# Two attention fronts: casts of the three-way split moved from VectorE to ScalarE and GpSimd, and a bias copy moved ahead of a memset

## The chip, the cores and the metric

The kernel runs on one core of a Trainium2 chip. The metric is the time of one execution on the device, in microseconds (us). A core has five engines with queues of their own: TensorE (PE: matrix products), VectorE (DVE), ScalarE (ACT), GpSimd (POOL), and SyncE (SP), which here only issues DMAs. Engines wait for each other through semaphores. What they work on lies in SBUF (128 partitions) or, for results of TensorE, in PSUM.

## The reference

The program is one pass of 2048 tokens of width 128 through four layers. Each layer is an attention and then a feed-forward block, with a layer norm before each. What matters here is the way into three of the attentions. With x the normalised tokens, layer 0 (banded, with a bias), layer 1 (full) and layer 2 (causal, with SiLU and head norms) compute

```
q, k, v = split(x @ qkv_w + qkv_b)            # layer 0: 16 heads of 8
local   = softmax(mask(q @ k.T / sqrt(8))) @ v # per head, a band of 128 keys

q, k, v = x @ Wq, x @ Wk, x @ Wv              # layer 1: the same, all keys
```

The scores are asked for in fp32, and the kernel forms them from bf16 products: every q and k is written as a sum of three bf16 numbers (parts 1, 2, 3), so that a product of two sums comes close to fp32.

## The kernel before, in words

The kernel is a sequence of stages. Each is a block with one program for each engine; the engines leave a block together, so a stage starts when the slowest engine has finished the one before. Inside a stage the order of each engine's work is the order in which the code stands, and semaphores tie the engines to each other.

`attention_front` is the stage in question. It runs three times: `l0a_front` (layer 0), `l1a_front` (layer 1) and `l2a_front` (layer 2, `head_scales` set). Its steps for layers 0 and 1:

- TensorE projects q and k in four chunks of 512 tokens each, in the order q0, k0, q1, k1, and so on (L1462), into four PSUM banks in turn. ScalarE evicts each chunk into `qT` or `kT`, adding the bias `bqk` (L1502). It waits for `zeroed`, which VectorE signals when the bias is there: in layer 0 by copying `bqk` onto itself (L1552), in layer 1 by a memset (L1547).
- TensorE then projects v (L1470), ScalarE evicts it (L1507), and in layer 0 GpSimd adds the value bias `bvr` to it (L1610), four instructions of 128x512.
- The split is done by VectorE, for each half of 1024 tokens and for q and k: part 1 is a bf16 cast of f (L1423); the rest r is f minus part 1 (L1425); part 2 is a cast of r (L1427); part 3 is r minus part 2 (L1429). `split` begins a half when all four chunks of q and k of that half are evicted. The semaphore `part_step` of a half of q or k counts these four steps.
- SyncE stores each part to DRAM as soon as its step is counted (L1440).
- TensorE picks the rows of head 0 out of the three parts (`pick_rows`, L168), for which it waits until `part_step` of that half is 4; ScalarE evicts them (`fill`, L177). Two PSUM banks `psF` are used in turn. The eight chunks go q, q, k, k of half 0, then the same of half 1.
- `make_picks` on GpSimd builds the selection matrices at the stage's start (L134 to L136), and `set_ones` on VectorE fills `kh` with ones (L126).

After the front comes the attention core, which loads the stored parts back, head by head.

In layer 2 the casts were already on ScalarE, since `head_scales` has a path of its own with other waits.

Of the kernel before, what the change touches and what calls it, by code (L numbers as in the profile page):

```python
# [1381 lines left out]
def attention_front(nc, g, name, first, weights, func=None, spread_queries=False):  # L1382
# [29 lines left out]

    def split(dve):

        for half in range(2):
            dve.wait_ge(qk_ready, NC * (half + 1))
            for step in range(4):
                for which in range(2):
                    sem, f, r, p1, p2, p3 = part_of(which, half)
                    if step:  # L1420
                        dve.wait_ge(sem, step)
                    if step == 0:
                        ins = nc.vector.tensor_copy(p1, f)  # L1423
                    elif step == 1:
                        ins = nc.vector.tensor_tensor(r, f, p1, ALU.subtract)  # L1425
                    elif step == 2:
                        ins = nc.vector.tensor_copy(p2, r)  # L1427
                    else:
                        ins = nc.vector.tensor_tensor(p3, r, p2, ALU.subtract)  # L1429
                    ins.then_inc(sem, 1)  # L1430

    with st.block() as block:
# [63 lines left out]
        def _(act):  # L1496
            act.wait_ge(w_loaded, w_count)
            act.wait_ge(zeroed, 1)
            for n in range(2 * NC):
                c, which = chunk(n)  # L1500
                act.wait_ge(projected, n + 1)
                nc.scalar.activation(qk[which][:, c * CH:(c + 1) * CH], psQ[n % 4][:], func,  # L1502
                                     bias=bqk[:, which:which + 1]).then_inc(qk_ready, 1)

            def value(c, banks):
                act.wait_ge(v_projected, 4 * (c + 1))
                nc.scalar.activation(g.V[:, 4 * c:4 * c + 4, :].rearrange("p a b -> p (a b)"), banks[c % len(banks)][:],  # L1507
                                     func).then_inc(v_ready, 1)

            def cast_first(which, half):  # L1510
                sem, f, r, p1, p2, p3 = part_of(which, half)
                act.wait_ge(scaled, NC * which + 2 * (half + 1))
                nc.scalar.activation(p1, f, ACT.Copy).then_inc(sem, 1)

# [30 lines left out]
        def _(dve):  # L1545
            if not has_bias:
                nc.vector.memset(bqk[:], 0.0).then_inc(zeroed, 1)  # L1547
                first.set_ones()
            else:
                first.set_ones()  # L1550
                dve.wait_ge(w_loaded, w_count)
                nc.vector.tensor_copy(bqk[:], bqk[:]).then_inc(zeroed, 1)  # L1552
            if not head_scales:
                split(dve)
                return
# [11 lines left out]
            def scale(which, half):  # L1567
                for c in range(2 * half, 2 * half + 2):
# [3 lines left out]
                    nc.vector.tensor_tensor(f, f, psQ[n % 4][:], ALU.mult).then_inc(scaled, 1)  # L1572

            def leave_first(which, half):
                sem, f, r, p1, p2, p3 = part_of(which, half)
                dve.wait_ge(sem, 1)
                nc.vector.tensor_tensor(r, f, p1, ALU.subtract).then_inc(sem, 1)

            def leave_second(which, half):
                sem, f, r, p1, p2, p3 = part_of(which, half)  # L1580
                dve.wait_ge(sem, 3)
                nc.vector.tensor_tensor(p3, r, p2, ALU.subtract).then_inc(sem, 1)

# [20 lines left out]
        @block.gpsimd  # L1604
        def _(pool):
            first.make_picks(pool, g)
            for c in range(NC if has_bias else 0):
                pool.wait_ge(v_ready, c + 1)
                v = g.V[:, 4 * c:4 * c + 4, :]
                nc.gpsimd.tensor_tensor(v, v, weights.bvr[:].unsqueeze(1).broadcast_to([P, 4, P]), ALU.add).then_inc(v_biased, 1)  # L1610
# [2784 lines left out]
```

## Time and profile before

| | us |
|---|---|
| three runs | 2612.56, 2603.31, 2613.4 |
| median | 2612.56 |
| profiled execution, its own time | 2607.94 |
| its span, first to last instruction | 2606.2 |
| mean granted TensorE clock | 0.896 |

The span is what the trace covers; the own time contains 1.7 us around it. An engine's busy share is taken over the whole span. Each front is a small stretch of it: `l0a_front` ends where ScalarE evicts its last picked rows at 50.6 us, `l1a_front` at 451.3 us. In rows by time the first number is the start in us from the span's start, the second the duration; an "x" with a number says that so many instructions are merged; what stands in brackets is how long the engine was idle before, and who ended that. The granted clock is a share of TensorE's full speed.

### The profile page before, as it was taken

Reading aid. Unit: us, or ns where it says so; the run is one execution under the profiler, and the core shown is the slowest. Engines: PE = TensorE matmul, PEld = TensorE weight load, DVE = VectorE, ACT = ScalarE, POOL = GpSimd, SP = SyncE. Lnnn points to the kernel's source line nnn. Section 1 sums busy time; section 2 is a strip of 40 time slices with the busy share of each in tenths; the row PEclk is TensorE's granted clock in tenths of the full one; section 3 lists DMA queues with packets and bytes.
Section 4 is the critical chain, followed back from the end, with each engine's and each line's share of the span. In section 5 each row is a group of like instructions: output and inputs, shape, how many; then the busy total and the mean of one; then the engine's idle time right before and its main releaser. Section 6 shows DMA issues by size and latency. Waiting matters only on the chain. (4 is left out here: it accounts for less than half of the span.)

```text
span 2606.2 us, 57526 instructions
## 1 busy us (share of the span) xinstructions
PE 2169.4 (83%) x22021; PEld 1134.5 (44%) x22050; DVE 1882.0 (72%) x2884; ACT 1510.9 (58%) x3177; POOL 742.8 (28%) x1323
## 2 busy tenths in 40 slices
PE   5998567699999999966866999999688888876688
PEld 2663334133333333225753444444347546655533
DVE  5556765999999999825457778786486596657577
ACT  2563553288888888852432777777468357542321
POOL 3780000000000000002740122222296386504356
PEclk8997777699999999986976999999899998987789
DMA  3220001511212112001123222221101010010000
GB/s 93 77 66 3 12 1 62 112 41 41 55 28 55 46 36 55 3 4 31 51 51 100 65 68 69 68 68 30 42 23 31 9 38 6 20 25 3 1 1 17
DMA packets 79725, 104.66 MB, mean 40 GB/s; under 512 B 35287, under 2 KB 53881, under 8 KB 79454
## 3 DMA queue, kind: packets, MB, share of 16 engines
q1 hardware_dynamic: 67102, 90.22, 13.2%
q10 hardware_dynamic: 9856, 5.64, 1.1%
q0 software_dynamic: 2496, 5.12, 0.7%
q8 instruction: 178, 2.92, 0.5%
q14 instruction: 93, 0.76, 0.1%
HBM read 80.53 MB, written 14.09 MB: 36 GB/s over the span
## 5 line engine op out<-in xcount | busy, mean ns | idle before, releaser
L978 DVE TENSOR_REDUCE l1a_core_mpart<-l1a_core_psA 128x1 f32<-128x1024 f32 x512 | 600.9, 1219 | 39.2 <-PE l1a_core_psA L890 27.7
L960 ACT ACTIVATE l1a_core_prob<-l1a_core_psB 128x512 f32<-128x512 f32 x1024 | 551.9, 596 | 101.2 <-PE l1a_core_psB L905 87.8
L1322 ACT ACTIVATE l2a_core_prob<-l2a_core_psB 128x384 f32<-128x384 f32 (+3 forms) x656 | 303.6, 526 | 133.6 <-PE l2a_core_psB L1260 129.8
L1347 DVE TENSOR_REDUCE l2a_core_mpart<-l2a_core_psA 128x1 f32<-128x1024 f32 (+4 forms) x352 | 291.1, 879 | 40.5 <-PE l2a_core_psA L1242 38.8
L917 PE MATMUL l1a_core_psV<-l1a_core_prob,l1a_core_vh 128*32 128x512 f32 x2048 | 266.5, 596 | 0.2 <-ACT l1a_core_prob L960 0.2
L905 PE MATMUL l1a_core_psB<-l1a_core_qh,l1a_core_kh 75*32 75x512 bf16 x2560 | 196.2, 383 | 0.5 <-ACT l1a_core_prob L960 0.5
L1276 PE MATMUL l2a_core_psV<-l2a_core_prob,l2a_core_vh 128*32 128x256 f32 (+3 forms) x1856 | 168.0, 419 | 0.4
L1187 POOL TENSOR_SCALAR_AFFINE_SELECT l2a_core_prob<-l2a_core_prob 128x128 f32<-128x128 f32 x256 | 73.9, 293 | 314.4 <-ACT l2a_core_prob L1322 310.8
L850 POOL CAST l1a_core_mb<-l1a_core_negm 128x16 bf16<-128x16 f32 x16 | 3.1, 196 | 472.4 <-PE l1a_core_psA L890 408.4
L1260 PE MATMUL l2a_core_psB<-l2a_core_qh,l2a_core_kh 75*32 75x512 bf16 (+3 forms) x1720 | 134.8, 338 | 0.9 <-ACT l2a_core_prob L1322 0.7
L905 PE MATMUL l1a_core_psB<-l1a_first_qh,l1a_first_kh 75*32 75x512 bf16 x1536 | 119.2, 387 | 4.8 <-ACT l1a_core_prob L960 4.8
L890 PE MATMUL l1a_core_psA<-l1a_first_ka,l1a_first_qa 64*128 64x512 bf16 x512 | 101.6, 414 | 18.4 <-DVE l1a_core_mpart L978 16.1
L724 DVE TENSOR_REDUCE l0a_core_mrow<-l0a_core_psA 128x4 f32<-128x1024 f32 x64 | 76.9, 1222 | 55.3 <-PE l0a_core_psA L631 55.3
L905 PEld LDWEIGHTS l1a_core_psB<-l1a_core_qh,l1a_core_kh 75*32 75x32 bf16 x2560 | 54.7, 95 | 141.5 <-ACT l1a_core_prob L960 87.9
L707 ACT ACTIVATE l0a_core_prob<-l0a_core_psB 128x512 f32<-128x512 f32 (+1 forms) x128 | 70.4, 586 | 60.0 <-PE l0a_core_psB L648 59.6
L890 PE MATMUL l1a_core_psA<-l1a_core_ka,l1a_core_qa 64*128 64x512 bf16 x512 | 96.4, 397 | 5.0 <-DVE l1a_core_mpart L978 3.5
L3753 PE MATMUL l2f_qkv_psP<-l2f_w,XnT 128*128 128x512 f32 x192 | 92.4, 621 | 7.1 <-DVE V L3844 4.9
L1260 PE MATMUL l2a_core_psB<-l2a_first_qh,l2a_first_kh 75*32 75x384 bf16 (+3 forms) x1032 | 82.6, 346 | 2.9 <-ACT l2a_core_prob L1322 2.7
L917 PEld LDWEIGHTS l1a_core_psV<-l1a_core_prob,l1a_core_vh 128*32 128x32 f32 x2048 | 62.9, 111 | 48.2 <-ACT l1a_core_prob L960 1.1
L1260 PEld LDWEIGHTS l2a_core_psB<-l2a_core_qh,l2a_core_kh 75*32 75x32 bf16 x1720 | 54.9, 95 | 62.2 <-ACT l2a_core_prob L1322 27.5
L4000 ACT ACTIVATE CT<-l2f_core_psS,l2f_core_nmx,l2f_core_rq 128x128 f32<-128x128 f32 x176 | 78.5, 473 | 5.8 <-DVE l2f_core_nmx L4016 5.7
L2603 ACT ACTIVATE l1e_h<-l1e_psH,l1d_bias 128x128 f32<-128x128 f32 x156 | 44.5, 368 | 56.2 <-PE l1e_psH L2561 56.2
(740 smaller groups left out, 4570.4 us busy)
## 6 DMA issues: line engine op xcount, KB each, us to landing
l2f_tab<-in_rotary SPq DMA_DIRECT2D x32, 128.0 KB, 2.1
l0a_core_qh<-qparts SPq DMA_DIRECT2D x36, 96.0 KB
l0a_core_kh<-kparts SPq DMA_DIRECT2D x36, 96.0 KB
l1a_core_qa<-qparts SPq DMA_DIRECT2D x32, 96.0 KB
l1a_core_ka<-kparts SPq DMA_DIRECT2D x32, 96.0 KB
l2a_core_qa<-qparts SPq DMA_DIRECT2D x32, 96.0 KB
l2a_core_ka<-kparts SPq DMA_DIRECT2D x32, 96.0 KB
l1a_core_qh<-qparts SPq DMA_DIRECT2D x30, 96.0 KB
```

What stands on the lines that cost most here:

```text
L724: nc.vector.tensor_reduce(mrow[:, 4 * n:4 * n + 4], psA[i % 2][:].rearrange("p (q k) -> p q k", q=4), AX.X, ALU.max).then_inc(a_freed, 1)
L890: ins = mm(ps[:, e * CH:(e + 1) * CH], qa[h % 2][rows, qb * P:(qb + 1) * P], ka[h % 2][rows, lo + e * CH:lo + (e + 1) * CH], start=True, s ...
L905: ins = mm(psB[u % 3][j * COLS:(j + 1) * COLS, :], kh[h % 3][0:QKM_ROWS, lo:lo + COLS], qh[h % 3][0:QKM_ROWS, c * CH:(c + 1) * CH], start= ...
L917: ins = mm(psV[32 * c:32 * c + 32, :], vh[h % 2][:, kb, :], prob[(u + c) % (2 * PER_KB)][:], start=kb == 0, stop=kb == NT - 1, skip_group_ ...
L960: nc.scalar.activation(prob[u % (2 * PER_KB)][:], psB[u % 3][:], ACT.Exp, scale=scale).then_inc(b_exped, 1)
L978: nc.vector.tensor_reduce(mpart[:, n // 2, n % 2:n % 2 + 1], psA[i % 2][:], AX.X, ALU.max).then_inc(a_freed, 1)
L1260: ins = mm(out.rearrange("p (c n) -> p c n", c=groups), kh[h % 3][0:QKM_ROWS, lo:lo + COLS], q4[:, c:c + groups, low * P:CH], start=True, ...
L1276: ins = mm(psV[32 * (c + i):32 * (c + i) + 32, low * P:CH], vh[h % 2][:, kb, :], prob[(NB * h + u) % RING][:, lo * P:(lo + 4 - low) * P], ...
L1322: nc.scalar.activation(prob[n % RING][:, 0:cols], psB[n % 3][:, 0:cols], ACT.Exp, scale=scale).then_inc(b_exped, 1)
L1347: ins = nc.vector.tensor_reduce(mpart[:, place, part:part + 1], psA[i % 2][:, lo * P:hi * P], AX.X, ALU.max)
L3753: ins = nc.tensor.matmul(psP[t % 2][:, j * BI:(j + 1) * BI], g.XnT[:, t * P:(t + 1) * P], w[:, j * BI:(j + 1) * BI], start=True, stop=True)
L4000: nc.scalar.activation(prob[n % 3][:, at(h):at(h) + P], psS[n % 2][:, at(h):at(h) + P], ACT.Exp, scale=rq[:, n, h:h + 1], bias=nmx[n % 2][ ...
```

## The change

Three things move in `attention_front`, for layers 0 and 1 alone:

- Part 1's cast goes to ScalarE, behind the eviction of the second chunk of each half (`cast_first`).
- Part 2's cast goes to GpSimd, after `make_picks` and ahead of the value bias. GpSimd takes q and k of half 0, then of half 1, and waits for its own cast to be counted before it goes on.
- VectorE keeps the subtractions, for each half r of q, r of k, part 3 of q, part 3 of k. Its copy of the bias stands ahead of the memset of ones in layer 0.

```
-                    if step == 0:
-                        ins = nc.vector.tensor_copy(p1, f)
-                    elif step == 1:
-                        ins = nc.vector.tensor_tensor(r, f, p1, ALU.subtract)
-                    elif step == 2:
-                        ins = nc.vector.tensor_copy(p2, r)
-                    else:
-                        ins = nc.vector.tensor_tensor(p3, r, p2, ALU.subtract)
...
             for n in range(2 * NC):
                 c, which = chunk(n)
                 act.wait_ge(projected, n + 1)
                 nc.scalar.activation(qk[which][:, c * CH:(c + 1) * CH], psQ[n % 4][:], func,
                                      bias=bqk[:, which:which + 1]).then_inc(qk_ready, 1)
+                if not head_scales and c % 2:
+                    cast_first(which, c // 2)
...
+            def cast_first(which, half):
+                sem, f, r, p1, p2, p3 = part_of(which, half)
+                if head_scales:
+                    act.wait_ge(scaled, NC * which + 2 * (half + 1))
+                else:
+                    act.wait_ge(qk_ready, NC * half + 3 + which)
+                nc.scalar.activation(p1, f, ACT.Copy).then_inc(sem, 1)
...
             else:
-                first.set_ones()
                 dve.wait_ge(w_loaded, w_count)
                 nc.vector.tensor_copy(bqk[:], bqk[:]).then_inc(zeroed, 1)
+                first.set_ones()
...
             if not head_scales:
-                split(dve)
+                for half in range(2):
+                    for which in range(2):
+                        leave_first(which, half)
+                    for which in range(2):
+                        leave_second(which, half)
                 return
...
             first.make_picks(pool, g)
+            for half in range(0 if head_scales else 2):
+                for which in range(2):
+                    sem, f, r, p1, p2, p3 = part_of(which, half)
+                    pool.wait_ge(sem, 2)
+                    nc.gpsimd.tensor_copy(p2, r).then_inc(sem, 1)
+                    pool.wait_ge(sem, 3)
```

`leave_first` waits for step 1 and subtracts part 1; `leave_second` waits for step 3 and subtracts part 2. Both were there for layer 2 and only move up.

VectorE's program in layer 0's front before, from the memset to the end of half 0 of the split (`partq0`, `partq1`, `partq2` are parts 1, 2 and 3 of q; `rest` is r):

```order
L126 MEMSET l0a_first_kh 128x2048
L1552 COPY front_bqk<-front_bqk 128x2
L1423 CAST l0a_first_partq0<-l0a_front_qT 128x1024
L1423 CAST l0a_first_partk0<-l0a_front_kT 128x1024
L1425 TENSOR_TENSOR l0a_front_restq<-l0a_front_qT,l0a_first_partq0 128x1024
L1425 TENSOR_TENSOR l0a_front_restk<-l0a_front_kT,l0a_first_partk0 128x1024
L1427 CAST l0a_first_partq1<-l0a_front_restq 128x1024
L1427 CAST l0a_first_partk1<-l0a_front_restk 128x1024
L1429 TENSOR_TENSOR l0a_first_partq2<-l0a_front_restq,l0a_first_partq1 128x1024
L1429 TENSOR_TENSOR l0a_first_partk2<-l0a_front_restk,l0a_first_partk1 128x1024
```

The same stretch of VectorE's program in the changed kernel:

```order
L1537 COPY front_bqk<-front_bqk 128x2
L126 MEMSET l0a_first_kh 128x2048
L1543 TENSOR_TENSOR l0a_front_restq<-l0a_front_qT,l0a_first_partq0 128x1024
L1543 TENSOR_TENSOR l0a_front_restk<-l0a_front_kT,l0a_first_partk0 128x1024
L1548 TENSOR_TENSOR l0a_first_partq2<-l0a_front_restq,l0a_first_partq1 128x1024
L1548 TENSOR_TENSOR l0a_first_partk2<-l0a_front_restk,l0a_first_partk1 128x1024
```

The four casts of a half are gone from VectorE, and the copy stands first; half 1 repeats the four subtractions.

GpSimd's program in layer 0's front, as a difference from before to after (the tile names are without numbers here; in brackets the semaphores waited for; ISA is a pair of instructions that configure GpSimd):

```order
 L134 COPY l0a_first_pick<-identb 8x24 x5
-L1610 ISA
-L1610 TENSOR_TENSOR V<-V,front_bvr 128x512 [waits l0a_front_v_ready] x4
+L1602 CAST l0a_first_partq<-l0a_front_restq 128x1024 [waits l0a_front_q_part_step0]
+L1602 CAST l0a_first_partk<-l0a_front_restk 128x1024 [waits l0a_front_k_part_step0,l0a_front_q_part_step0]
+L1602 CAST l0a_first_partq<-l0a_front_restq 128x1024 [waits l0a_front_q_part_step1,l0a_front_k_part_step0]
+L1602 CAST l0a_first_partk<-l0a_front_restk 128x1024 [waits l0a_front_k_part_step1,l0a_front_q_part_step1]
+L1607 ISA
+L1607 TENSOR_TENSOR V<-V,front_bvr 128x512 [waits l0a_front_v_ready,l0a_front_k_part_step1]
+L1607 TENSOR_TENSOR V<-V,front_bvr 128x512 [waits l0a_front_v_ready] x3
```

Four casts come in ahead of the configuration pair and the four adds of the value bias, which moves both behind the split of half 1.

## Rows read from the trace of the kernel before

**Rows 1.** Page, part 1: busy us, share of the span, instructions

```profile
PE 2169.4 (83%) x22021; PEld 1134.5 (44%) x22050; DVE 1882.0 (72%) x2884; ACT 1510.9 (58%) x3177; POOL 742.8 (28%) x1323
```

**Rows 2.** By time, VectorE, layer 0's front: start, duration, what, idle before

```profile
23.12 1.76 DVE L126 MEMSET l0a_first_kh<- 128x2048 bf16 x1 [1.89 <-PEq L65]
...
27.45 0.69 DVE L1423 CAST l0a_first_partq<-l0a_front_qT 128x1024 bf16<-128x1024 f32 x1 [2.54 <-ACT l0a_front_kT L1502]
...
28.66 1.22 DVE L1425 TENSOR_TENSOR l0a_front_restq<-l0a_front_qT,l0a_first_partq 128x1024 f32<-128x1024 f32 x1
...
31.54 1.77 DVE L1427 CAST l0a_first_partk<-l0a_front_restk 128x1024 bf16<-128x1024 f32 x1
33.23 2.28 DVE L1429 TENSOR_TENSOR l0a_first_partq<-l0a_front_restq,l0a_first_partq 128x1024 bf16<-128x1024 f32 x1
...
43.38 1.21 DVE L1429 TENSOR_TENSOR l0a_first_partq<-l0a_front_restq,l0a_first_partq 128x1024 bf16<-128x1024 f32 x1
44.52 1.21 DVE L1429 TENSOR_TENSOR l0a_first_partk<-l0a_front_restk,l0a_first_partk 128x1024 bf16<-128x1024 f32 x1
```

**Rows 3.** By time, GpSimd, layer 0's front: the first three bias adds

```profile
31.38 1.38 POOL L1610 TENSOR_TENSOR V<-V,front_bvr 128x512 f32<-128x512 f32 x1 [6.94 <-ACT V L1507]
...
32.71 1.72 POOL L1610 TENSOR_TENSOR V<-V,front_bvr 128x512 f32<-128x512 f32 x1
...
34.39 2.24 POOL L1610 TENSOR_TENSOR V<-V,front_bvr 128x512 f32<-128x512 f32 x1
```

**Rows 4.** By time, ScalarE, layer 0's front: evictions of projections and of picks

```profile
25.00 0.69 ACT L1502 ACTIVATE l0a_front_qT<-l0a_front_psQ,front_bqk 128x512 f32<-128x512 f32 x1 [2.65 <-DVE front_bqk L1552]
...
28.95 0.69 ACT L1502 ACTIVATE l0a_front_qT<-l0a_front_psQ,front_bqk 128x512 f32<-128x512 f32 x1 [0.17 <-PE l0a_front_psQ L1462]
29.80 0.69 ACT L1502 ACTIVATE l0a_front_kT<-l0a_front_psQ,front_bqk 128x512 f32<-128x512 f32 x1 [0.17 <-PE l0a_front_psQ L1462]
...
46.18 0.59 ACT L177 ACTIVATE l0a_first_qh<-l0a_front_psF 72x512 bf16<-72x512 f32 x1 [5.80 <-PE l0a_front_psF L168]
...
50.02 0.59 ACT L177 ACTIVATE l0a_first_kh<-l0a_front_psF 72x512 bf16<-72x512 f32 x1 [0.69 <-PE l0a_front_psF L168]
```

**Rows 5.** By time, VectorE, layer 1's front: first and last two of the split

```profile
432.45 0.69 DVE L1423 CAST l1a_first_partq<-l1a_front_qT 128x1024 bf16<-128x1024 f32 x1 [5.25 <-ACT l1a_front_kT L1502]
...
444.08 1.22 DVE L1429 TENSOR_TENSOR l1a_first_partq<-l1a_front_restq,l1a_first_partq 128x1024 bf16<-128x1024 f32 x1
445.22 1.22 DVE L1429 TENSOR_TENSOR l1a_first_partk<-l1a_front_restk,l1a_first_partk 128x1024 bf16<-128x1024 f32 x1
```

**Rows 6.** By time, ScalarE, layer 1's front: third eviction, last picked rows

```profile
430.44 0.69 ACT L1502 ACTIVATE l1a_front_qT<-l1a_front_psQ,front_bqk 128x512 f32<-128x512 f32 x1 [1.02 <-PE l1a_front_psQ L1462]
...
450.69 0.60 ACT L177 ACTIVATE l1a_first_ka<-l1a_front_psF 128x512 bf16<-128x512 f32 x1 [0.68 <-PE l1a_front_psF L168]
```

**Rows 7.** Groups by line, GpSimd: busy us, mean ns, idle before

```profile
L3813 POOL TENSOR_TENSOR CT<-CT,V 128x512 f32<-128x512 f32 x32 | 40.7, 1273 | 18.1 <-DVE V L3844 18.1
...
L3909 POOL COPY l2f_core_back<-l2f_att_V 64x512 f32<-64x512 f32 x32 | 19.5, 608 | 1.9
...
L1166 POOL COPY l2a_core_vh<-V 128x128 f32<-128x128 f32 x16 | 4.7, 294 | 0.1
```

**Rows 8.** One tile's instructions, layer 2's first cast: ns min/median/max, first and last start

```profile
L1513 ACT ACTIVATE l2a_first_partq<-l2a_front_qT x2: 1056/1056/1057, 1370.8 to 1374.5; 128x1024 bf16<-128x1024 f32 x2
```

**Rows 9.** Stretches: us, busy of five engines, then granted clock, DMA share, GB/s

```profile
36.00:37.50 1.50, 1.11 (x6) 0.33 (x3) 1.50 (x1) 0.94 (x2) 1.50 (x2) 1.00 0.46 175
...
45.00:48.00 3.00, 3.00 (x8) 1.20 (x7) 0.73 (x1) 1.14 (x2) 0.00 (x0) 0.50 0.49 184
...
445.30:448.00 2.70, 2.64 (x7) 0.91 (x8) 1.14 (x2) 0.60 (x1) 0.00 (x0) 0.50 0.70 263
```

**Rows 10.** Two lines' instructions: GpSimd's configuration pair, ns, start us

```profile
L1610 POOLq MODIFY_POOL_CONFIG  x2: 1/1/1, 24.4 to 24.4; - x2
...
L232 POOLq MODIFY_POOL_CONFIG  x2: 11/11/11, 1.2 to 1.2; - x2
```

**Rows 11.** By time, GpSimd at the program's start, behind the first such pair

```profile
1.26 0.28 POOL L232 TENSOR_SCALAR_AFFINE_SELECT ident<-ident 128x128 f32<-128x128 f32 x1 [0.24 <-POOL ident L229]
```

More of the change, by code:

```diff
@@ L1411, in part_of @@
         return (part_step[which][half], qk[which][:, cols], rest[which][:, cols], *(x[:, cols] for x in parts[which]))
[L1413 to L1421, printed above, removed]
-                    if step == 0:
-                        ins = nc.vector.tensor_copy(p1, f)
-                    elif step == 1:
-                        ins = nc.vector.tensor_tensor(r, f, p1, ALU.subtract)
-                    elif step == 2:
-                        ins = nc.vector.tensor_copy(p2, r)
-                    else:
-                        ins = nc.vector.tensor_tensor(p3, r, p2, ALU.subtract)
-                    ins.then_inc(sem, 1)
     with st.block() as block:
@@ L1508, in value @@
                                      func).then_inc(v_ready, 1)
[L1510 to L1513, printed above, removed]
             def cast_second(which, half):
@@ L1549, in _, with leave_first, leave_second @@
             else:
-                first.set_ones()
                 dve.wait_ge(w_loaded, w_count)
                 nc.vector.tensor_copy(bqk[:], bqk[:]).then_inc(zeroed, 1)
-            if not head_scales:
-                split(dve)
+                first.set_ones()
+            def leave_first(which, half):
+                sem, f, r, p1, p2, p3 = part_of(which, half)
+                dve.wait_ge(sem, 1)
+                nc.vector.tensor_tensor(r, f, p1, ALU.subtract).then_inc(sem, 1)
+            def leave_second(which, half):
+                sem, f, r, p1, p2, p3 = part_of(which, half)
+                dve.wait_ge(sem, 3)
+                nc.vector.tensor_tensor(p3, r, p2, ALU.subtract).then_inc(sem, 1)
+            if not head_scales:
+                for half in range(2):
[3 more added lines that the diff above has]
+                        leave_second(which, half)
                 return
@@ L1572, in scale @@
                     nc.vector.tensor_tensor(f, f, psQ[n % 4][:], ALU.mult).then_inc(scaled, 1)
[L1574 to L1582, printed above, removed]
             for n in range(2 * NC):
@@ L1606, in _ @@
             first.make_picks(pool, g)
+            for half in range(0 if head_scales else 2):
+                for which in range(2):
+                    sem, f, r, p1, p2, p3 = part_of(which, half)
+                    pool.wait_ge(sem, 2)
+                    nc.gpsimd.tensor_copy(p2, r).then_inc(sem, 1)
+                    pool.wait_ge(sem, 3)
             for c in range(NC if has_bias else 0):
```

## The prediction, made before the changed kernel ran

> **What bounds the kernel now.** I read the page's busy line first, then the instructions in order of time of the two fronts that the change touches, engine by engine, then the grouped rows of GpSimd for prices. TensorE is busy 83% of the span [rows 1], but that is a mean over many stages; the change touches two of them, and a stage begins only when all engines have left the one before. So what counts in each is its last instruction. In layer 0's front that is the eighth ScalarE eviction of picked rows, begun at 50.02 and 0.59 long: 50.61 [rows 4]; in layer 1's it is 450.69 + 0.60 = 451.29 [rows 6]. Followed back, both hang on VectorE. Layer 0: VectorE begins its first cast at 27.45, when the fourth projection chunk is evicted, and runs without a gap to the last third part at 44.52 + 1.21 = 45.73 [rows 2]. Layer 1: 432.45 to 445.22 + 1.22 = 446.44 [rows 5]. The rest is TensorE's picks: they begin when the q third part of half 1 is there (44.59 and 445.30) and then come 1.28 us apart, (50.02 - 46.18) / 3 [rows 4], because TensorE has fallen to its lower level there (granted 0.50, that is 1.2 GHz) while the first half's picks ran at 1.00, 2.4 GHz [rows 9]. That tail is 50.61 - 44.59 = 6.02 us in layer 0 and 5.99 us in layer 1.
>
> The second thing to see is in layer 0. While GpSimd adds the value bias, each VectorE instruction in flight is about 1.07 us longer: a cast of 0.69 takes 1.77, a subtraction of 1.22 takes 2.28 [rows 2]; and GpSimd's adds take 1.38, 1.72 and 2.24 [rows 3], each ending about 1.1 us after the VectorE instruction before it. The two engines take turns, one whole instruction each. Four VectorE instructions paid for that, 4 x 1.07 = 4.3 us of this front.
>
> **The change part by part.** *Bias copy first.* It lets ScalarE begin at the first projection instead of at 25.00 [rows 4]. The evictions at 28.95 and 29.80 follow TensorE's projections, 0.85 apart, not ScalarE, so this shortens nothing at the end; it lets the third eviction, five projections before the eighth, begin at 29.80 - 5 x 0.85 = 25.5 and end near 26.2, where the first cast can follow.
>
> *First casts on ScalarE.* 2 x 4 casts of 1.06 us [rows 8] replace VectorE casts of 0.69. They stand between evictions that wait for TensorE; the value evictions move back by some 1.3 us, and picks wait for those only at the first half, where there is room. Cost on the path: zero; cover gone, it is at most the 1.3 us.
>
> *Second casts on GpSimd.* The before-trace has no GpSimd cast of 128x1024. The nearest rows are copies with one input: 294 ns for 128 elements a lane, 608 for 512 [rows 7], so 0.82 ns an element and 0.61 + 512 x 0.82 = 1.03; I take 1.05. Bounds: below, VectorE's own 0.69 [rows 2]; above, the two-input add, 1.27 for 512, so 2.5 for 1024 [rows 7].
>
> *What VectorE then does.* Eight subtractions instead of eight plus eight casts in each front. Were they free of GpSimd, a half would be short. But a subtraction reads two tiles from SBUF and the cast reads SBUF, and rows 2 and 3 show that these two engines alternate. And the order itself is a chain: GpSimd's cast of q needs VectorE's first subtraction; the third part needs the cast. So I let the shared turns go one after another: 4 x 1.13 (a subtraction of 1.22 at its back-to-back pitch) + 2 x 1.05 + two hand-overs of 0.1 = 6.8 us for a half. What VectorE needed in layer 1 for a half was (446.44 - 432.45) / 2 = 7.0; so little is won there.
>
> The Trainium skill, "SBUF — State Buffer", section "Who interferes with whom", says that a VectorE instruction with two SBUF inputs and a GpSimd instruction that reads SBUF lock each other out for a whole instruction, whether or not GpSimd has two inputs. No run here shows it for a one-input cast; by that rule the sum below stands, without it the rival "side by side" does.
>
> Layer 0: first cast 26.2 to 27.2; half 0 from 27.2 to 34.0; half 1 to 40.8. The four bias adds now come after the last GpSimd cast (about 39.1), where they take turns with the last subtraction, which ends between 40.8 and 41.9. The q third part of half 1 ends at 38.6 to 39.6, plus 6.0 of tail: 44.6 to 45.6. GpSimd: 39.1 + 4 x 1.1 + one turn of 1.1 and hand-overs = 45.0. So the stage ends at about 45.1 instead of 50.61: -5.5 us. Of that 4.3 is the end of the collisions with the bias, the rest the earlier start and the two casts fewer.
>
> Layer 1, which has no bias: third eviction at 430.44 + 0.69 [rows 6], first cast 431.2 to 432.3, half 0 to 439.1, half 1 to 445.9. Its q third part comes at 443.7 or 444.7, by who gets the turn first (445.30 before), plus 6.0: 449.7 or 450.7 against 451.29. I take -1.1 us.
>
> *A piece that the bias drags along.* GpSimd's program has a pair of configuration instructions just before the first bias add; it ran at 24.4, and the add began at 31.38, as soon as the values were there [rows 3, 10]. Whatever the pair sets off was hidden in those 6.9 us. After the change it stands behind the four casts, straight before adds that are ready. Bounds: 0.24 us, the idle time behind the same pair before GpSimd's first select at 1.26 [rows 10, 11], and 6.9 us. I take 0.2, since that is the same instruction on the same engine; the upper end is a rival.
>
> The layer 2 front has head scales and keeps its code. The fronts' successors see the same data and begin with the same clock at its lower level. Sum: -5.5 - 1.1 = -6.6 us: a span of 2599.6 against 2606.2, and 2601.3 against the profiled execution's 2607.94. That execution lies 4.6 under the median of the runs, 2612.56, whose other values are 2603.31 and 2613.4. The mean of all four is 2609.3, and I set the sum on that: 2602.7 us.
>
> **The rivals.** *Side by side.* The cast does not take turns with the subtraction. For it: only a two-input GpSimd instruction was seen colliding. Against it: VectorE was slowed by the same amount in a one-input cast as in a subtraction, so the number of inputs did not matter on that side. Then a half is 4 x 1.13 + 0.2 = 4.7 us, the first 0.6 more while it waits for the cast of k: layer 0's half 1 ends near 37.5 and layer 1's near 442.3. With the tail behind the q third parts the stages end near 42.5 and, since the first half's picks are only through at about 443 there, 448: -8.1 and -3.3, and some 2 us more if TensorE stays at 2.4 GHz, where a pick takes half. About -13: 2596.
>
> *Configuration exposed.* The pair costs its hidden 6.9 us. GpSimd ends at 39.1 + 6.9 + 4 x 1.1 = 50.4, which leaves 0.2 of layer 0's gain and 1.3 in all: 2608.0. Against it stand rows 10 and 11; for it, that those came at the program's start, when the engine may have been set up already.
>
> The Trainium skill, "GPSIMD Engine Reference", section "2.1 Instruction dispatch", gives approximately 6 us (5.95) for the first call after such a load. By that figure layer 0 would end near 49.5 and the whole would gain some 2.2 us, about 2607; the 0.24 us of rows 10 and 11 speaks against it.
>
> *Slow casts, the other side.* A conversion on GpSimd costs like its two-input add: 2.5 us. Every cast lies in the chain, eight of them: 8 x 1.4 = 11.4 us more, against 6.6 won: +4.8 us, 2614.1. It decides from a cast of 1.05 + 6.6 / 8 = 1.9 us on. For it: no 1024-wide conversion in the trace; against: the copies' slope.
>
> **How the numbers follow.** Forecast 0.62, side by side 0.12, configuration exposed 0.16, slow casts 0.10. The runs scatter about 5 us to either side, so the forecast's own range is 2597 to 2609; with the rivals I give 2592 to 2613. A measurement of this kernel tells about 0.5% from no change, 13 us: faster means under 2599.5, slower over 2625.6. Faster: 0.62 x 0.27 + 0.12 x 0.75 + 0.16 x 0.1 = 0.28 (the forecast lies 3 us off that line, inside the scatter). Slower: 0.03. The same: 0.69.
>
> **What would show it.** Right: GpSimd casts of about 1.05 us, those issued under a running subtraction stretched towards 2; VectorE subtractions of 1.22 and some of 2.2; layer 0's front ending near 45 with GpSimd's last add or the last eviction; layer 1's near 450, picks 1.28 us apart; every later stage shifted by one constant. Wrong: bare 1.05 and 1.22 throughout and a last third part of layer 1 near 442 (side by side); a gap of several us between the fourth cast and the first add (configuration); casts near 2.5; or a core whose first loads wait for the stores of the parts, issued as late as the last subtraction.

## The result, and the profile after

The changed kernel takes 2602.61 us in the median of 20 runs, the one before 2612.3 us in 20 runs beside them. The ratio is 0.9956 with a 95% interval of 0.9945 to 0.9966, so the change saves 11.5 us (8.9 to 14.4). A second comparison (below, under the kernels unchanged) gives 0.9972 (0.9957 to 0.9987), 7.3 us (3.4 to 11.2). The forecast was 2602.7 us and a gain of 6.6: the time is met, the gain lies inside the second interval and under the first. That the time is met to 0.1 us is luck: the forecast counted from 2609.3, 3.0 us under the median before, and its gain was 3.1 us under the difference of the medians, 9.7. Both gains are under the 0.5% that the forecast asked for to call a kernel faster; the outcome is the one that it held most likely, "the same" (0.69).

The profiled execution took 2600.83 us, its span is 2599.1. The busy line of its page, which answers to [rows 1]:

```profile
PE 2166.1 (83%) x22021; PEld 1129.0 (43%) x22050; DVE 1873.2 (72%) x2868; ACT 1517.7 (58%) x3185; POOL 755.3 (29%) x1331
```

The shares tell nothing: 16 instructions have left VectorE, eight have come to ScalarE and eight to GpSimd. What happened stands in the two fronts. VectorE in layer 0's front by time (start, duration, what, in brackets idle time before and who ended it), which answers to [rows 2]:

```profile
22.57 0.82 DVE L1537 COPY front_bqk<-front_bqk 128x2 f32<-128x2 f32 x1 [1.33 <-PEq L65]
...
27.23 1.23 DVE L1543 TENSOR_TENSOR l0a_front_restq<-l0a_front_qT,l0a_first_partq 128x1024 f32<-128x1024 f32 x1 [2.36 <-ACT l0a_first_partq L1486]
28.89 1.74 DVE L1543 TENSOR_TENSOR l0a_front_restk<-l0a_front_kT,l0a_first_partk 128x1024 f32<-128x1024 f32 x1 [0.44 <-ACT l0a_first_partk L1486]
30.56 1.21 DVE L1548 TENSOR_TENSOR l0a_first_partq<-l0a_front_restq,l0a_first_partq 128x1024 bf16<-128x1024 f32 x1
...
33.85 1.22 DVE L1543 TENSOR_TENSOR l0a_front_restq<-l0a_front_qT,l0a_first_partq 128x1024 f32<-128x1024 f32 x1
...
37.13 1.23 DVE L1548 TENSOR_TENSOR l0a_first_partq<-l0a_front_restq,l0a_first_partq 128x1024 bf16<-128x1024 f32 x1 [0.93 <-POOL l0a_first_partq L1602]
39.29 1.23 DVE L1548 TENSOR_TENSOR l0a_first_partk<-l0a_front_restk,l0a_first_partk 128x1024 bf16<-128x1024 f32 x1 [0.93 <-POOL l0a_first_partk L1602]
```

GpSimd in the same stretch, which answers to [rows 3]:

```profile
28.52 1.04 POOL L1602 CAST l0a_first_partq<-l0a_front_restq 128x1024 bf16<-128x1024 f32 x1 [4.18 <-DVE l0a_front_restq L1543]
30.77 1.90 POOL L1602 CAST l0a_first_partk<-l0a_front_restk 128x1024 bf16<-128x1024 f32 x1 [1.22 <-DVE l0a_front_restk L1543]
35.20 1.90 POOL L1602 CAST l0a_first_partq<-l0a_front_restq 128x1024 bf16<-128x1024 f32 x1 [2.53 <-DVE l0a_front_restq L1543]
37.16 2.10 POOL L1602 CAST l0a_first_partk<-l0a_front_restk 128x1024 bf16<-128x1024 f32 x1
39.34 5.95 POOL L1607 TENSOR_TENSOR V<-V,front_bvr 128x512 f32<-128x512 f32 x4
```

Read the two side by side. A cast that meets no subtraction takes 1.04 us (28.52). The subtraction that starts while it runs (28.89) waits for its end at 29.56 and ends 1.07 us behind it: 1.74. The cast that starts under a subtraction (30.77, under 30.56 to 31.77) waits in its turn: 1.90. VectorE idles about 0.93 before every third part but the first, since that needs the cast. A half takes 33.85 - 27.23 = 6.6 us and 40.52 - 33.85 = 6.7. GpSimd's adds start 0.08 us behind its last cast and end at 45.29, the last instruction of the stage.

ScalarE there, which answers to [rows 4], first and third eviction, first cast, first and last of the last four picks:

```profile
23.79 0.69 ACT L1491 ACTIVATE l0a_front_qT<-l0a_front_psQ,front_bqk 128x512 f32<-128x512 f32 x1 [1.53 <-PE l0a_front_psQ L1443]
...
25.42 0.69 ACT L1491 ACTIVATE l0a_front_qT<-l0a_front_psQ,front_bqk 128x512 f32<-128x512 f32 x1 [0.17 <-PE l0a_front_psQ L1443]
26.14 1.06 ACT L1486 ACTIVATE l0a_first_partq<-l0a_front_qT 128x1024 bf16<-128x1024 f32 x1
...
39.94 0.59 ACT L177 ACTIVATE l0a_first_qh<-l0a_front_psF 72x512 bf16<-72x512 f32 x1 [1.95 <-PE l0a_front_psF L168]
...
43.78 0.59 ACT L177 ACTIVATE l0a_first_kh<-l0a_front_psF 72x512 bf16<-72x512 f32 x1 [0.69 <-PE l0a_front_psF L168]
```

The picks' last eviction ends at 44.37, 6.01 us behind the third part of q (37.13 + 1.23), 1.28 us apart as before. TensorE's clock there, granted clock in the third column from the right, answers to [rows 9]:

```profile
39.50:42.50 3.00, 3.00 (x8) 1.15 (x7) 1.02 (x1) 1.19 (x2) 3.00 (x2) 0.50 0.70 262
```

Layer 1's front, ScalarE, VectorE and one cast of GpSimd by time, which answers to [rows 5, 6]:

```profile
421.49 0.69 ACT L1491 ACTIVATE l1a_front_qT<-l1a_front_psQ,front_bqk 128x512 f32<-128x512 f32 x1 [0.36 <-PE l1a_front_psQ L1443]
...
423.29 1.23 DVE L1543 TENSOR_TENSOR l1a_front_restq<-l1a_front_qT,l1a_first_partq 128x1024 f32<-128x1024 f32 x1 [4.10 <-ACT l1a_first_partq L1486]
...
433.20 1.23 DVE L1548 TENSOR_TENSOR l1a_first_partq<-l1a_front_restq,l1a_first_partq 128x1024 bf16<-128x1024 f32 x1 [0.93 <-POOL l1a_first_partq L1602]
433.23 2.10 POOL L1602 CAST l1a_first_partk<-l1a_front_restk 128x1024 bf16<-128x1024 f32 x1
435.36 1.23 DVE L1548 TENSOR_TENSOR l1a_first_partk<-l1a_front_restk,l1a_first_partk 128x1024 bf16<-128x1024 f32 x1 [0.93 <-POOL l1a_first_partk L1602]
...
439.81 0.60 ACT L177 ACTIVATE l1a_first_ka<-l1a_front_psF 128x512 bf16<-128x512 f32 x1 [0.68 <-PE l1a_front_psF L168]
```

From TensorE's first instruction in a front to its first in the next stage, layer 0's front went from 29.06 to 23.51 us and layer 1's from 27.09 to 24.22: 5.55 and 2.87. The third parts of half 1 end at 434.43 and 436.59, the stage 5.98 us behind the first of them.

### The profile page after: what moved, and what is told of

Read it like the earlier page. It is cut to its first block and busy times, and to the rows that moved or that the text cites. A ratio compares the mean times of both kernels' runs of the same rounds, so it can differ in the third digit from the quotient of the medians.

```text
span 2599.1 us, 57534 instructions
## 1 busy us (share of the span) xinstructions
PE 2166.1 (83%) x22021; PEld 1129.0 (43%) x22050; DVE 1873.2 (72%) x2868; ACT 1517.7 (58%) x3185; POOL 755.3 (29%) x1331
## 5 line engine op out<-in xcount | busy, mean ns | idle before, releaser
L724 DVE TENSOR_REDUCE l0a_core_mrow<-l0a_core_psA 128x4 f32<-128x1024 f32 x64 | 77.0, 1223 | 53.0 <-PE l0a_core_psA L631 52.8
L3750 PE MATMUL l2f_qkv_psP<-l2f_w,XnT 128*128 128x512 f32 x192 | 97.8, 652 | 8.3 <-DVE V L3841 6.0
L1260 PE MATMUL l2a_core_psB<-l2a_first_qh,l2a_first_kh 75*32 75x512 bf16 (+3 forms) x1032 | 82.6, 346 | 2.9 <-ACT l2a_core_prob L1322 2.7
```

What stands on the lines that cost most here:

```text
L724: nc.vector.tensor_reduce(mrow[:, 4 * n:4 * n + 4], psA[i % 2][:].rearrange("p (q k) -> p q k", q=4), AX.X, ALU.max).then_inc(a_freed, 1)
L1260: ins = mm(out.rearrange("p (c n) -> p c n", c=groups), kh[h % 3][0:QKM_ROWS, lo:lo + COLS], q4[:, c:c + groups, low * P:CH], start=True, ...
L3750: ins = nc.tensor.matmul(psP[t % 2][:, j * BI:(j + 1) * BI], g.XnT[:, t * P:(t + 1) * P], w[:, j * BI:(j + 1) * BI], start=True, stop=True)
```

## The experiments

The question was which part of the change brings what, and whether the two engines really take turns. In the table, a front runs from TensorE's first instruction in it to its first in the next stage; "chain" is the part of it behind the third eviction, where TensorE's first projections no longer count. All in us, one trace each.

| kernel | layer 0 front | chain | layer 1 front | chain |
|---|---|---|---|---|
| before, three traces | 29.06, 30.67, 31.04 | 25.57, 25.85, 25.84 | 27.09, 27.09, 25.42 | 21.59, 21.59, 21.16 |
| after, three traces | 23.51, 25.83, 25.16 | 20.66, 20.67, 20.66 | 24.22, 24.22, 24.22 | 19.67, 19.67, 19.67 |
| before, bias last | 24.94 | 21.45 | 27.09 | 21.59 |
| after, second casts on VectorE | 22.93 | 20.08 | 24.06 | 19.51 |
| after, third part of q zero | 23.00 | 18.75 | 22.60 | 18.05 |
| after, memset first | 25.13 | 20.66 | 24.22 | 19.67 |
| q first, bias on VectorE | 23.60 | 18.58 | 22.88 | 18.63 |

**The bias order alone.** The kernel before, with one wait on GpSimd:

```
+            if has_bias:
+                pool.wait_ge(part_step[1][1], 4)
             for c in range(NC if has_bias else 0):
                 pool.wait_ge(v_ready, c + 1)
```

> The kernel before, with one edit: in layer 0's front GpSimd begins the value bias only when the last third part of k is counted. No cast is moved. Theory of turns (GpSimd and VectorE exclude each other instruction by instruction when VectorE reads two SBUF tiles or casts): no VectorE instruction of the split in layer 0 is stretched, the split takes 14.0 us as in layer 1 instead of 18.3, its last subtraction ends near 41.5, the picks' tail of 6.0 us behind the q third part (40.3) ends near 46.3, GpSimd's adds near 45.7: layer 0's front shorter by about 4.3 us, layer 1's unchanged, the whole about 4 us (0.17%) faster. Rival (what pays is that VectorE has fewer instructions): no cast is gone, so nothing is won in either front. Rival (the configuration pair of GpSimd is dear when it is not hidden): it is hidden here as before, so this run says nothing on it.

Its layer 0 front by time, VectorE's first and last step of the split, the adds, and the last pick:

```profile
27.38 0.69 DVE L1423 CAST l0a_first_partq<-l0a_front_qT 128x1024 bf16<-128x1024 f32 x1 [2.54 <-ACT l0a_front_kT L1502]
...
40.15 1.21 DVE L1429 TENSOR_TENSOR l0a_first_partk<-l0a_front_restk,l0a_first_partk 128x1024 bf16<-128x1024 f32 x1
...
41.45 4.92 POOL L1612 TENSOR_TENSOR V<-V,front_bvr 128x512 f32<-128x512 f32 x4 [17.09 <-DVE l0a_first_partk L1429]
...
45.65 0.59 ACT L177 ACTIVATE l0a_first_kh<-l0a_front_psF 72x512 bf16<-72x512 f32 x1 [0.69 <-PE l0a_front_psF L168]
```

The split takes 41.36 - 27.38 = 14.0 us instead of 45.73 - 27.45 = 18.3, no cast is over 0.69 and no subtraction over 1.22. The front is 4.12 us shorter, layer 1's is the same. The time: 2602.49 us over 12 runs against 2608.53 over 26, ratio 0.9981 (0.9968 to 0.9994), 5.0 us (1.6 to 8.3). So the end of the collisions with the value bias is worth 4.1 us of this front by itself, and it needs no engine change.

**Second casts back on VectorE.** The changed kernel, its bias behind the last third part:

```
                 for half in range(2):
-                    for which in range(2):
-                        leave_first(which, half)
-                    for which in range(2):
-                        leave_second(which, half)
+                    for step in (leave_first, cast_rest, leave_second):
+                        for which in range(2):
+                            step(which, half)
...
-                    nc.gpsimd.tensor_copy(p2, r).then_inc(sem, 1)
...
+            if has_bias:
+                pool.wait_ge(part_step[1][1], 4)
```

`cast_rest` is that copy on VectorE.

> The changed kernel, with the second casts back on VectorE (in the order r of q, r of k, part 2 of q, part 2 of k, part 3 of q, part 3 of k) and the value bias behind the last third part of k. Theory of turns: a half of the split takes 4 x 1.13 + 2 x 0.6 + 0.1 = 5.8 us instead of 6.6, all subtractions 1.22; layer 0's front ends near 44.2 (45.3 in the changed kernel), with picks that still end 6.0 us behind the q third part at about 38.2; layer 1's is 0.2 us shorter than in the changed kernel, since the q third part comes only 0.2 us earlier in this order though the k one comes 1.2 us earlier. Whole: about 1.3 us faster than the changed kernel, 9 to 10 us faster than before. Rival (fewer instructions on VectorE pay): four more casts of 0.6 in each front make the fronts 2.4 us longer each than in the changed kernel.

Layer 0's front by time:

```profile
30.05 0.69 DVE L1548 CAST l0a_first_partq<-l0a_front_restq 128x1024 bf16<-128x1024 f32 x1
...
38.14 1.22 DVE L1553 TENSOR_TENSOR l0a_first_partk<-l0a_front_restk,l0a_first_partk 128x1024 bf16<-128x1024 f32 x1
39.44 4.92 POOL L1607 TENSOR_TENSOR V<-V,front_bvr 128x512 f32<-128x512 f32 x4 [15.07 <-DVE l0a_first_partk L1553]
...
43.61 0.59 ACT L177 ACTIVATE l0a_first_kh<-l0a_front_psF 72x512 bf16<-72x512 f32 x1 [0.69 <-PE l0a_front_psF L168]
```

VectorE is through at 39.36 instead of 40.52, the adds end at 44.36 instead of 45.29. Layer 0's chain is 0.58 us shorter than in the changed kernel and layer 1's 0.16. In layer 0 the forecast was 1.1; the adds, not the picks (44.20), are last. The time, 2598.62 us over 12 runs, ratio 0.9967 (0.9954 to 0.9981), can't be told from that of the changed kernel (0.9972 in the same comparison). So the move of the second casts to GpSimd costs a little and gains nothing: a cast of 1.04 in turns with subtractions is worth less than one of 0.69 in line. What layer 1 won, it won by the first casts on ScalarE.

**Are these turns?** The changed kernel, with the third part of q set to zero by a memset, which reads nothing (this part of the split is not computed):

```
-                    for which in range(2):
-                        leave_second(which, half)
+                    sem, p3 = part_step[0][half], part_of(0, half)[5]
+                    dve.wait_ge(sem, 3)
+                    nc.vector.memset(p3, 0.0).then_inc(sem, 1)
+                    leave_second(1, half)
```

> The changed kernel, with the third part of q set to zero by VectorE (a memset, which reads nothing) instead of computed: the third part is left out of the result. Theory of turns: GpSimd's cast of r of k, which in the changed kernel takes 1.90 to 2.10 us because it is issued under that subtraction, takes 1.04 now, as its first cast does, the third part of k comes about 0.9 us earlier, and a half takes about 5.8 us instead of 6.6. Rival (the second and later casts are slow in themselves, by the tile or by GpSimd's state): they stay at 1.9 to 2.1, and a half at 6.6.

Layer 1's front by time, GpSimd's four casts, the subtraction beside the third and one of VectorE's memsets:

```profile
418.59 1.04 POOL L1604 CAST l1a_first_partq<-l1a_front_restq 128x1024 bf16<-128x1024 f32 x1 [4.28 <-DVE l1a_front_restq L1543]
420.84 1.04 POOL L1604 CAST l1a_first_partk<-l1a_front_restk 128x1024 bf16<-128x1024 f32 x1 [1.22 <-DVE l1a_front_restk L1543]
424.19 1.22 DVE L1543 TENSOR_TENSOR l1a_front_restk<-l1a_front_kT,l1a_first_partk 128x1024 f32<-128x1024 f32 x1
424.41 1.90 POOL L1604 CAST l1a_first_partq<-l1a_front_restq 128x1024 bf16<-128x1024 f32 x1 [2.53 <-DVE l1a_front_restq L1543]
426.37 1.04 POOL L1604 CAST l1a_first_partk<-l1a_front_restk 128x1024 bf16<-128x1024 f32 x1
...
426.48 0.48 DVE L1556 MEMSET l1a_first_partq<- 128x512 uint32 x1 [1.07 <-POOL l1a_first_partq L1604]
```

Both casts of k, which took 1.90 and 2.10 under a subtraction, take 1.04 beside the memset; the one that still runs under a subtraction (424.41, under 424.19 to 425.41) keeps its 1.90. That separates the two causes: it is the subtraction beside it that stretches a cast, not the place in the program. Its halves take 5.8 and 5.6 us (5.8 expected), and layer 1's chain is 1.62 us shorter.

**The memset ahead of the bias copy again.** The changed kernel with two lines swapped:

```
             else:
+                first.set_ones()
                 dve.wait_ge(w_loaded, w_count)
                 nc.vector.tensor_copy(bqk[:], bqk[:]).then_inc(zeroed, 1)
-                first.set_ones()
```

> The changed kernel with VectorE's memset ahead of the bias copy again. Theory: ScalarE's first eviction comes 2.34 us behind the front's start instead of 1.22, the third at 3.5 instead of 2.85, and VectorE's chain and all behind it move by that: layer 0's front 23.51 + 0.65 = 24.2 us if TensorE's projections run at the same clock; layer 1's front 24.22 as it was. Rival (evictions follow TensorE's projections anyway): third eviction at 2.85 and a front of 23.5.

Its first and third eviction by time:

```profile
25.05 0.69 ACT L1491 ACTIVATE l0a_front_qT<-l0a_front_psQ,front_bqk 128x512 f32<-128x512 f32 x1 [2.65 <-DVE front_bqk L1538]
...
27.18 0.69 ACT L1491 ACTIVATE l0a_front_qT<-l0a_front_psQ,front_bqk 128x512 f32<-128x512 f32 x1 [0.17 <-PE l0a_front_psQ L1443]
```

And the third eviction in a third trace of the changed kernel:

```profile
27.20 0.69 ACT L1491 ACTIVATE l0a_front_qT<-l0a_front_psQ,front_bqk 128x512 f32<-128x512 f32 x1 [0.17 <-PE l0a_front_psQ L1443]
```

Neither number was met. The third eviction came at 4.47 us behind the front's start, not 3.5 or 2.85, because TensorE's first projections ran slower in this execution: four began in the first 3 us, seven in the first traces of before and after. In both traces the third eviction waits for TensorE, 27.18 or 27.20, so the earlier copy is worth nothing there. Where the projections are fast it is worth 3.49 - 2.85 = 0.64 us (first traces of before and after). They were fast in 4 of 11 traces (before, after, bias last, second casts on VectorE), with the copy first or not.

**The kernels unchanged, for more traces.** The changed kernel was timed again in five rounds, and profiled a third time; the kernel before was profiled twice more.

> The changed kernel once more, for a second trace. If the gain lies in the two fronts, layer 0's front again lasts about 23.5 us from its first projection to the core's first product (29.1 before) and layer 1's about 24.2 (27.1 before), 8.4 us together, while other stages differ from the first trace by up to some us in both directions (layer 0's core by up to 2, layer 2's feed-forward by up to 4). If part of the gain of 9.7 us between the medians belongs to layer 0's core (1.6 us shorter in the first trace of the changed kernel), that core is again 149.7 us long and not 151.3.

> The kernel before, unchanged, for a second trace. Its first trace had a layer 0 core of 151.25 us in length where the five other traces had 144.4 to 149.7, and a first wait of TensorE for one small load there of 4.1 us where they had 0.5 to 3.4. Theory (this length is scatter of the loads at the core's start and of the clock behind them, not the change): layer 0's front 29.1 and layer 1's 27.1 as in the first trace, and a core that may come out anywhere from 144 to 152. Rival (the change shortens the core by 2 us or more): the core is 151 again.

> The kernel before once more, for a third trace. In its two traces so far the normalisation behind layer 1's attention takes 7.8 us and the router behind it 45.7; in six of seven traces of the changed kernel and its variants, one of which leaves layer 1 as it was, they take 6.2 to 6.3 and 44.1 to 44.4, in the seventh 7.3 and 45.5, with the same instructions on TensorE at a lower granted clock. Theory (scatter of the moment at which the clock rises, not bound to the change): one of three short stages among the new traces, 6.2 here or 7.8 in the changed kernel. Rival (these 3.0 us come with the change and belong to its gain): 7.8 and 45.7 again.

> The changed kernel once more, for a third trace. Layer 1's front 24.22, as twice before; layer 0's front between 23.5 and 25.8, by TensorE's clock at its start. Theory (scatter): the normalisation 6.2 or 7.8 us. Rival (bound to the change): 6.2 and a router of 44.2 to 44.3 again.

Of these expectations, layer 1's front came as said (24.22, 27.09 and 24.22). Layer 0's front missed 23.5 and 29.1 in the second traces (25.83 and 30.67) and fell inside 23.5 to 25.8 in the third of after (25.16). Layer 0's core missed in both second traces: 144.4 us in that of after, 5.3 under its first, and 154.8 in that of before, over the 144 to 152 of the theory.

The second measurement of the changed kernel: 2600.02 us over 9 runs against 2608.53 over 26, the 0.9972 above. Its layer 0 front was 25.83, not 23.5: the three evictions that come first show why.

```profile
24.89 0.69 ACT L1491 ACTIVATE l0a_front_qT<-l0a_front_psQ,front_bqk 128x512 f32<-128x512 f32 x1 [2.48 <-PE l0a_front_psQ L1443]
26.50 0.69 ACT L1491 ACTIVATE l0a_front_kT<-l0a_front_psQ,front_bqk 128x512 f32<-128x512 f32 x1 [0.93 <-PE l0a_front_psQ L1443]
27.88 0.69 ACT L1491 ACTIVATE l0a_front_qT<-l0a_front_psQ,front_bqk 128x512 f32<-128x512 f32 x1 [0.69 <-PE l0a_front_psQ L1443]
```

They are up to 1.6 us apart, where the first trace had 0.8; behind the third the chain is the same within 0.01 us. The three means are 30.26 and 24.83 us for layer 0's front (5.4 won) and 26.53 and 24.22 for layer 1's (2.3 won).

In the third trace of before, layer 1's front was 25.42 instead of 27.09. Its third eviction and last pick by time:

```profile
428.22 0.69 ACT L1502 ACTIVATE l1a_front_qT<-l1a_front_psQ,front_bqk 128x512 f32<-128x512 f32 x1 [0.17 <-PE l1a_front_psQ L1462]
...
448.04 0.60 ACT L177 ACTIVATE l1a_first_ka<-l1a_front_psF 128x512 bf16<-128x512 f32 x1 [0.68 <-PE l1a_front_psF L168]
```

The first 4 us of this front as windows, for the third trace of before and then for the first of before and of after (granted clock third from the right):

```profile
423.96:427.96 4.00, 4.00 (x6) 1.79 (x7) 1.82 (x2) 1.29 (x2) 2.95 (x17) 0.65 0.00 0
```

```profile
424.94:428.94 4.00, 4.00 (x5) 1.82 (x6) 1.82 (x2) 0.89 (x2) 2.95 (x17) 0.50 0.02 4
```

```profile
416.94:420.94 4.00, 4.00 (x6) 1.70 (x7) 1.82 (x2) 1.19 (x2) 2.95 (x17) 0.57 0.00 0
```

Microsecond by microsecond the granted clock reads 0.50, 0.50, 0.58, 1.00 from the start in the third trace of before; 0.50 for six microseconds, then 0.90, in the first of before; and 0.65, 0.50, 0.50, 0.64, 1.00 in the first of after. TensorE is thus mostly at 1.2 GHz at first and comes to 2.4 GHz after a different time; the third eviction follows at 4.26, 5.50 and 4.55 us behind the start. So of the 2.87 us that the first pair of traces shows, 0.95 is the moment at which the clock rose, in code that is the same in both kernels, and the part of the changed code is what the chains show: 21.59 - 19.67 = 1.92, or 21.16 - 19.67 = 1.49. Whether the 0.95 is chance is not shown: the third eviction comes at 5.49 or 5.50 us in three of the four traces with layer 1 as before (bias last is the fourth), and at 4.54 or 4.55 in six of the seven others.

Two more stages differ between the first traces. Layer 0's core was 151.25 us before and 149.65 after; over all traces it was 149.1 to 154.8 before and 144.4 to 152.0 after. It goes with the landing of one small load at its start, as the waits of TensorE show (who waited for what, us, times, longest), before first, then the second trace of after:

```profile
PE l0a_core_psB L648 <- DMA l0a_first_qh<-l0a_core_mT: 4.1, 1, 4.1
```

```profile
PE l0a_core_psB L648 <- DMA l0a_first_qh<-l0a_core_mT: 0.5, 1, 0.5
```

The wait was 4.1, 3.8 and 2.3 us in the traces of before, 3.4, 0.5 and 2.0 in those of after. Over all eleven traces the core takes 144.4 to 147.2 us where the wait is at most 1.4, and 149.1 to 154.8 where it is 2.0 or more; both kinds occur with the casts where they were and with them moved. What delays the load was not tested, and the means of the three, 151.7 and 148.7 us, do not rule out that a part of these 3.0 us comes with the change. The other place is the normalisation and the router behind layer 1's attention, together 53.4, 53.5 and 52.5 us in the traces of before and 50.4, 50.6 and 50.3 in those of after. TensorE's sixteen products there, before and after, by time:

```profile
1152.08 6.72 PE L1626 MATMUL l1a_norm_psD<-den,spread 128*128 128x256 f32 x16 [6.72 <-DVE den L1634]
```

```profile
1141.38 5.13 PE L1623 MATMUL l1a_norm_psD<-den,spread 128*128 128x256 f32 x16 [6.72 <-DVE den L1631]
```

They are the same instructions behind the same wait of 6.72 us. Neither expectation for before was met: its third trace had 7.19 and 45.34, between the two numbers. The third of after had 6.20 and 44.12, about what the rival had said. Bias last, with layer 1 as before, had 50.3 and the variant with a zero part 52.8, so it isn't the changed code in layer 1. Whether these 2 to 3 us come with a kernel or with an execution stays open.

**q first, and the bias on VectorE.** What the runs had shown was put together: the first casts on ScalarE, the second on VectorE, all of q before k, the bias adds behind them on VectorE, GpSimd out of it.

```
                 for half in range(2):
-                    for step in (leave_first, cast_rest, leave_second):
-                        for which in range(2):
+                    for which in range(2):
+                        for step in (leave_first, cast_rest, leave_second):
                             step(which, half)
+                for c in range(NC if has_bias else 0):
+                    dve.wait_ge(v_ready, c + 1)
+                    v = g.V[:, 4 * c:4 * c + 4, :]
+                    nc.vector.tensor_tensor(v, v, weights.bvr[:].unsqueeze(1).broadcast_to([P, 4, P]), ALU.add).then_inc(v_biased, 1)
```

> First casts on ScalarE, second casts on VectorE, q wholly before k in each half, and the four value bias adds on VectorE behind the last third part. Theory (the end hangs on q's third part of half 1 and on k's, and the picks behind each come 1.28 us apart): q's third part is there some 2.8 us earlier in its half, the picks of k then wait for k's third part, and the last eviction ends 1.55 + 1.28 + 0.59 = 3.4 us behind that part instead of some 4.9; four adds of about 0.65 on VectorE end before it. Layer 0's front 23.51 - 2.5 = 21.0, layer 1's 24.22 - 1.5 = 22.7, in all 4.0 us under the changed kernel, some 2598. Rival (each step of q alone waits for the one before it on the same engine, and the pipeline drains between them): a half becomes 0.5 us longer or more and nothing is won over second casts on VectorE in pairs (layer 1's front 24.1).

Layer 0's front by time, the two last third parts, the adds and the last pick:

```profile
37.77 1.23 DVE L1553 TENSOR_TENSOR l0a_first_partq<-l0a_front_restq,l0a_first_partq 128x1024 bf16<-128x1024 f32 x1
...
40.89 1.23 DVE L1553 TENSOR_TENSOR l0a_first_partk<-l0a_front_restk,l0a_first_partk 128x1024 bf16<-128x1024 f32 x1
42.03 2.49 DVE L1563 TENSOR_TENSOR V<-V,front_bvr 128x512 f32<-128x512 f32 x4
...
44.97 0.59 ACT L177 ACTIVATE l0a_first_kh<-l0a_front_psF 72x512 bf16<-72x512 f32 x1 [0.69 <-PE l0a_front_psF L168]
```

The four adds take 2.49 us instead of GpSimd's 4.92, and the last pick ends 45.56 - 42.12 = 3.4 us behind the third part of k, as expected. The chains are 2.1 us (layer 0) and 1.0 us (layer 1) shorter than in the changed kernel, against 2.5 and 1.5. A half takes 6.25 us of VectorE (35.78 to 42.03) against 5.75 with q and k in turn: the half microsecond of the rival is there, but the picks win more than that. The front itself came out at 23.60, since TensorE's projections were slow again. In the time this isn't to be seen: 2604.75 us over 12 runs against 2611.26 over 17, ratio 0.9971 (0.9953 to 0.9990). Its chains, 3.1 us under those of the changed kernel, are the shortest of the kernels that compute every part; that it is the faster kernel is not shown.

## Why the prediction was right, point by point

**Turns, and what they cost.** Right, and in layer 0 nearly to the tenth: a bare cast 1.04 (1.05 taken), stretched ones 1.90 to 2.10 ("towards 2"), halves of 6.6 and 6.7 (6.8), the last subtraction at 40.52 (40.8), GpSimd's last add at 45.29 (45.0), the stage 5.55 us shorter (5.5). One sign failed: no subtraction took 2.2; the longest took 1.74, one in each front. The Trainium skill, "SBUF — State Buffer", section "Who interferes with whom", has the rule for a VectorE instruction with two SBUF inputs beside a GpSimd instruction that reads SBUF, without a word on the number of the latter's inputs; the trace agrees for a cast with one input, 1.04 us beside a memset and 1.90 under a subtraction. The rival *side by side* falls by the 1.74 and the 1.90.

**What layer 0 is made of.** The working put 4.3 us to the collisions with the bias and the rest to the earlier start and the two casts fewer. The bias order alone gave 4.12. The rest, 1.4, is 1.37 in the chain from ScalarE's casts (21.45 to 20.08), 0.64 from the earlier copy, in executions with fast projections only, and 0.58 that GpSimd's casts take back. ScalarE's casts were taken at zero on the path; nearly so, since the first subtraction of k waits 0.44 us for the cast of k (28.89).

**Layer 1.** The mechanism was right and the term was too small: 1.1 forecast, 2.87 in the first pair of traces. 0.95 of it is TensorE's clock at the front's start, which also differs between traces of before (third eviction at 5.50 and 4.26 us); the sum had no term for it. The other 1.92 (1.49 against that third trace) is the step "its q third part comes at 443.7 or 444.7, by who gets the turn first": counted from the third eviction, the third part of q came 434.43 - 421.49 = 12.94 us behind it, where the two cases had 13.26 and 14.26. VectorE got the turn (its third part began at 433.20, GpSimd's cast of k at 433.23 and then lasted 2.10), so the better case held in every trace, and the halves were 0.1 to 0.2 us shorter than 6.8. The better case alone would have made the term 1.6, between the 1.49 and the 1.92; the middle of the two should not have been taken. q's cast ends first and its third part stands next on VectorE, while GpSimd has to start the next cast; the trace gives VectorE that turn by 0.03 us.

**The configuration pair.** Right at 0.2 or less:

```profile
L1607 POOL TENSOR_TENSOR V<-V,front_bvr x4: 1256/1256/2293, 39.3 to 44.0; 128x512 f32<-128x512 f32 x4
L1607 POOLq MODIFY_POOL_CONFIG  x2: 6/6/6, 39.2 to 39.2; - x2
```

The cast before it ends at 39.26 and the first add begins at 39.34; three of the four adds take 1256 ns, and the first is 2293 because it meets the last subtraction (39.29). The 6 us that the Trainium skill, "GPSIMD Engine Reference", section "2.1 Instruction dispatch", gives for the first call to a freshly loaded kernel were not seen here, nor at the program's start; whether either pair loaded anything no run shows. The rival *configuration exposed* falls. *Slow casts* falls by the 1.04. (Its sum has a slip: eight times 1.45 is 11.6, not 11.4, which changes nothing.)

**The tail.** Right: 6.01 and 5.98 us behind the third part of q, with TensorE at 1.2 GHz.

**Later stages.** "Every later stage shifted by one constant" was wrong: from one trace to another of the same kernel, layer 0's core differs by up to 7.6 us and the two stages behind layer 1's attention together by up to 1.0. Scatter of this size can part two measurements of the same change (11.5 and 7.3 us, with intervals that overlap); that it did is not shown. What is shown of the change is 5.4 + 2.3 = 7.7 us in the means of the fronts, or 5.1 + 1.8 = 6.9 in the means of their chains; the rest of the first measurement has no place in the changed code. In the means of the three traces the core is 3.0 us shorter and normalisation and router 2.7, in code that did not change; whether that comes with the change stays open.

## What to carry to other kernels

When VectorE is the chain, look first for the GpSimd instruction that runs beside it: putting it behind the chain gave 4.1 us of the 5.5, with one wait. The casts handed to ScalarE gained (1.4 us of layer 0's chain), those handed to GpSimd did not, since each takes turns with the subtractions of two SBUF tiles beside it. Order a chain by what its first consumer needs: all of q before k brought 0.9 us in layer 1 (18.63 against 19.51), where the casts on GpSimd had cost 0.2. And compare stages from an instruction behind the clock's rise: in a single pair of traces, 0.95 us of the difference was TensorE's clock ahead of the changed code.

## What the runs showed of the hardware that was not expected

TensorE's first projections in layer 0's front come in two speeds, seven or four begun in the first 3 us, while the granted clock reads 1.00 in both; 7 of 11 traces had the slow one, and it brought the third eviction 1.0 to 2.3 us later than the fast one with the copy in the same place. A load of 12 KB at the start of layer 0's core kept TensorE waiting 0.5 to 4.1 us in the same program; around the end of the wait of 4.1 us (67.7) the granted clock was 0.59 from 65 to 70 us and 0.50 from 70 to 75, behind a wait of 0.5 us (second trace of after) it stayed at 1.00. The stage's length lay between 144.4 and 154.8 us over all traces. A VectorE add of 128x512 with two SBUF inputs took 2.49 / 4 = 0.62 us, GpSimd's 1.23 (4.92 / 4) when nothing ran beside it.
